# One mask product per score bank in a fused mixer, attention and experts kernel

## The chip, the cores and the metric

The kernel runs on one core of a Trainium2 chip. The metric is the device time of one execution in microseconds (us); lower is better. TensorE is called PE here, VectorE DVE, ScalarE ACT, GpSimd POOL and SyncE SP.

## The reference

The input is 8 batches of 512 tokens of width 256, in float32. Three parts follow each other.

- A gated mixer: layer norm, input projection to 2 x 512 columns, a causal convolution of four taps, SiLU, a gate, output projection.
- Causal self-attention with 16 heads of 16 columns, whose queries and keys are normalised per head.
- Four dense experts, each token weighted by its two best.

What the change touches is the attention's masked scores:

```
scores = jnp.einsum('bhqd,bhkd->bhqk', q, k) * HD ** (-0.5)
causal = jnp.tril(jnp.ones((T, T), bool))
scores = jnp.where(causal[None, None], scores, -jnp.inf)
attn = jax.nn.softmax(scores, axis=-1)
ao = jnp.einsum('bhqk,bhkd->bhqd', attn, v)
```

## The kernel before

The program has two blocks, one after the other. The first (to about 955 us of the span) does mixer and attention, the second the experts. The change lies in the first alone.

**Turns.** The first block runs in turns. A turn works on up to four batches at once: the mixer of batch b+2, the query, key and value products of b+1, the attention of b, and the tail of b-1. Turns 3 to 6 are one loop body with everything in it; those before and after lack parts. A turn has 40 slots: 8 pairs of heads with 5 slots each. Each engine runs its own instruction stream in program order, and the tables FRONT and ODD, written out by hand, say in which slot a piece of the mixer or of the output projection is issued. The last piece of the input projection is in slot 14, the SiLU in slot 17, the gate product in 19, the mixer's output projection from 22.

**Scores.** For each pair, PE computes the causal scores twice. `scores_for_max` (L958 to L967) makes them with queries in the partitions, into one of two banks `mx_bank`, and DVE takes row maxima from it (`maxima`, L764 to L774). The maxima are negated by DVE (L780, L782), turned by PE in the pair's second slot (`max_transposed`, L972), copied by ACT (L555) and written by a small DMA (L560) into two rows of `qS`. The pair's first score product waits for that DMA (L977). `scores` (L974 to L983) then makes the scores again with keys in the partitions and the maxima already subtracted, into one of two banks `st_bank`, and ACT takes the exponential of a whole bank into `pt` (L566). `values_summed` (L994) multiplies `pt` with the values.

**Units.** With 512 tokens a head has four row blocks of 128, and a causal block has 512, 384, 256 or 128 columns. A bank holds 512 columns, so a pair's eight blocks fill five banks ("units"): the full block of head 0, then 384 and 128 of head 0, the same two banks for head 1, and the two 256 blocks of both heads. Three of five banks hold two blocks. Each slot does one unit of each kind of score.

**Masks.** Every block has one diagonal square of 128 x 128. Its mask (-1e30 above or below the diagonal) is added on PE by a product of a bfloat16 identity with a bfloat16 mask (L966, L982), right behind its block's product, which is one pass over "float32r" operands. That is 8 mask products a pair for each kind of score.

`st_bank` and `mx_bank` are given back by semaphore counts of one per unit, and SP reloads `qS` and `kS` for a later pair (`stack`, L347 to L360) when the last unit's products are done.

Of the kernel before, what the change touches and what calls it, by code (L numbers as in the profile page):

```python
# [28 lines left out]
P = 128  # L29
# [99 lines left out]
def mixer_attention_experts(nc, d, scratch, out):  # L129
    B, T, D = d["x"].shape  # L130
# [11 lines left out]
    SR = 96  # L142
# [8 lines left out]
    with ExitStack() as ctx:  # L151
        def sem(name):
            return ctx.enter_context(nc.semaphore(name))
# [6 lines left out]
        with ExitStack() as first:  # L160
            def sb(name, shape, dt=F32):
                return first.enter_context(nc.sbuf_tensor(name, shape, dt))
# [3 lines left out]
            ident16 = sb("ident16", [P, P], BF16)  # L166
            mask_q = sb("mask_q", [P, P], BF16)
            mask_k = sb("mask_k", [P, P], BF16)
# [8 lines left out]
            at = {}  # L177
# [11 lines left out]
            u = sb("u", [P, NT, D])  # L189
# [27 lines left out]
            qS, kS = sb("qS", [P, SLOTS, 2, T], F32R), sb("kS", [P, SLOTS, 2, T], F32R)  # L217
# [37 lines left out]
            mx_full, mx_read = sem("mx_full"), sem("mx_read")  # L255
            st_full, exp_done = sem("st_full"), sem("exp_done")
# [20 lines left out]
            def units(descending):  # L277


                w = (lambda i: (i + 1) * P) if descending else (lambda j: (NT - j) * P)  # L280
                full, three, two, one = (3, 2, 1, 0) if descending else (0, 1, 2, 3)
                res = []
                for h in range(2):
                    res.append([(h, full, 0, w(full))])
                    res.append([(h, three, 0, w(three)), (h, one, w(three), w(one))])
                res.append([(0, two, 0, w(two)), (1, two, w(two), w(two))])
                return res

            MAX_UNITS, ST_UNITS = units(True), units(False)
            PU = NPAIR * UNITS  # L290
            pt_at = {}
# [31 lines left out]
            with nc.Block() as block:  # L323
# [558 lines left out]
                def _(pe):  # L882
                    mm = nc.tensor.matmul
# [9 lines left out]
                    def transposes(bank, sources):  # L893
                        for i, src in enumerate(sources):
                            last = nc.tensor.transpose(bank[:, i * P:(i + 1) * P], src, ident[:])
                        return last

                    pe.wait_ge(w_loaded, 16 * 2)
                    for m in range(2 * IC):
                        for c in range(KC):  # L900
                            last = mm(mx_bank[0][:, m:m + 1], win_f[:, c, m * P:(m + 1) * P], at["norm_b"][:, c:c + 1],
                                      start=(c == 0), stop=(c == KC - 1))
# [49 lines left out]
                    def qk_transposes(t, b, c):  # L952
# [2 lines left out]
                        bank = fb.wait_free(pe, t, f"qt{c}")  # L955
                        fb.now_full(transposes(bank, [qk_raw[:, i, c * P:(c + 1) * P] for i in range(NT)]), f"qt{c}")

                    def scores_for_max(b, pair, n):  # L958
                        s, k = pair % SLOTS, pair * UNITS + n
                        if n == 0:  # L960
                            pe.wait_ge(stacked[s], b * (NPAIR // SLOTS * 32) + (pair // SLOTS + 1) * 32)
                        pe.wait_ge(mx_read, b * PU + k + 1)
                        t = mx_bank[k % 2]
                        for h, i, c, w in MAX_UNITS[n]:
                            mm(t[:, c:c + w], qS[0:SR, s, h, i * P:(i + 1) * P], kS[0:SR, s, h, 0:w], start=True, stop=False)  # L965
                            last = mm(t[:, c + i * P:c + w], ident16[:], mask_q[:], start=False, stop=True)  # L966
                        last.then_inc(mx_full, 1)  # L967

                    def max_transposed(t, b, pair, slot_pair):
                        pe.wait_ge(nm_ready, 2 * (b * NPAIR + pair) + 2)  # L970
# [3 lines left out]
                    def scores(b, pair, n):  # L974
                        s, k = pair % SLOTS, pair * UNITS + n
                        if n == 0:
                            pe.wait_ge(rows[pair % 2], b * (NPAIR * 8) + (pair // 2 + 1) * 16)  # L977
                        pe.wait_ge(exp_done, b * PU + k + 1)
                        t = st_bank[k % 2]
                        for h, j, c, w in ST_UNITS[n]:  # L980
                            mm(t[:, c:c + w], kS[0:SR + 2, s, h, j * P:(j + 1) * P], qS[0:SR + 2, s, h, j * P:T], start=True, stop=False)  # L981
                            last = mm(t[:, c:c + P], ident16[:], mask_k[:], start=False, stop=True)  # L982
                        last.then_inc(st_full, 1)  # L983

                    def values_summed(t, b, g, use):
                        pe.wait_ge(exp_done, b * PU + (2 * g + 2) * UNITS + 2)
# [33 lines left out]
                    def turn(t, tail, att, nxt, qkv, mix):  # L1020
# [3 lines left out]
                        for slot in range(PU):  # L1024
                            p, n = slot // UNITS, slot % UNITS
                            if att is not None:
                                scores(att, p, n)
                            if of_pair(att, nxt, p + 2) is not None:
                                scores_for_max(*of_pair(att, nxt, p + 2), n)
# [500 lines left out]
```

## Time and profile before

| what | value |
|---|---|
| time, median of 3 runs | 1615.5 us (1615.43 to 1623.36) |
| profiled execution, its own time | 1624.05 us |
| its span in the trace | 1622.4 us |
| first block, mixer and attention | 0 to about 955 us of the span |
| PE busy, share of the span | 87% |
| mean granted PE clock over the span | 0.92 of full |

The time of the profiled execution is 8.5 us over the median and holds 1.65 us outside its span. Matmuls are pipelined and the ends of their records are modelled, so the cost of a product is best read from the distance between two starts.

### The profile page before, as it was taken

How to read it: one execution, taken by the hardware profiler on the slowest of the kernel's cores; microseconds unless marked ns; L12 is line 12 of the kernel's file. 1: busy time of each engine (PE TensorE's matmuls, PEld its weight loads, DVE VectorE, ACT ScalarE, POOL GpSimd, SP SyncE). 2: the span in 40 equal slices, each digit the busy share in tenths (PEclk: the TensorE clock that was granted, in tenths of full speed). 3: DMA queues.
4: the chain of work that ended last, by engine and by line, in shares of the span. 5: the costliest groups of instructions: out<-in, count | busy, mean ns of one | idle time of the engine just before them, and what ended most of it. 6: DMA issues, size and time to landing. Idle time of an engine off the chain costs nothing. (4 is left out here: it accounts for less than half of the span.)

```text
span 1622.4 us, 23129 instructions
## 1 busy us (share of the span) xinstructions
PE 1412.0 (87%) x8000; PEld 1098.9 (68%) x8000; DVE 814.0 (50%) x1974; ACT 637.7 (39%) x1108; POOL 260.0 (16%) x362
## 2 busy tenths in 40 slices
PE   5466989989898898989968639999999999999997
PEld 4244756667566675755645337979797979797986
DVE  5565857678676776766634224242423232323322
ACT  3041554546455463553534235151515151515140
POOL 4252315132241412413000000000000000000000
PEclk9676999999989999898988859999999999999999
DMA  2013122322323223232322051010101010101000
GB/s 80 14 41 103 66 89 83 118 77 81 107 78 109 85 70 105 81 107 68 111 63 84 9 204 37 1 40 1 39 0 39 0 39 0 39 0 39 5 10 13
DMA packets 47517, 94.67 MB, mean 58 GB/s; under 512 B 4304, under 2 KB 26064, under 8 KB 47056
## 3 DMA queue, kind: packets, MB, share of 16 engines
q1 hardware_dynamic: 42832, 80.61, 15.3%
q0 software_dynamic: 3456, 12.58, 2.6%
q8 instruction: 38, 0.62, 0.2%
q10 hardware_dynamic: 1152, 0.52, 0.1%
q14 instruction: 39, 0.32, 0.1%
HBM read 59.63 MB, written 33.55 MB: 57 GB/s over the span
## 5 line engine op out<-in xcount | busy, mean ns | idle before, releaser
L566 ACT ACTIVATE pt<-bank 128x512 f32<-128x512 f32 x320 | 190.3, 597 | 163.8 <-PE bank L982 159.1
L773 DVE TENSOR_REDUCE mxs<-bank 128x1 f32<-128x512 f32 (+2 forms) x384 | 183.2, 507 | 96.3 <-PE bank L966 89.9
L965 PE MATMUL bank<-kS,qS 96*128 96x512 f32 (+3 forms) x512 | 192.0, 419 | 33.4 <-DVE mxs L773 27.4
L981 PE MATMUL bank<-qS,kS 98*128 98x512 f32 (+3 forms) x512 | 183.1, 402 | 38.4 <-DMA qS<-nmT 37.8
L965 PEld LDWEIGHTS bank<-kS,qS 96*128 96x128 f32 x512 | 110.6, 216 | 41.5 <-DVE mxs L773 21.3
L981 PEld LDWEIGHTS bank<-qS,kS 98*128 98x128 f32 x512 | 105.4, 206 | 49.0 <-DMA qS<-nmT 39.0
L1249 ACT ACTIVATE exact<-bank 128x512 f32<-128x512 f32 x80 | 47.9, 599 | 202.6 <-PE bank L1448 199.5
L1347 DVE TENSOR_TENSOR h_l<-exact,h_h 128x512 fp32r<-128x512 f32 x80 | 55.1, 692 | 132.7 <-ACT h_h L1250 132.3
L966 PE MATMUL bank<-mask_q,ident 128*128 128x128 bf16 x512 | 119.0, 242 | 0.0
L982 PE MATMUL bank<-mask_k,ident 128*128 128x128 bf16 x512 | 116.9, 239 | 0.0
L1362 DVE SCALAR_TENSOR_TENSOR xr_sb<-bank,wts,xr_sb 128x192 f32<-128x192 f32 x128 | 47.5, 413 | 129.2 <-PE bank L1462 129.2
L1448 PE MATMUL bank<-h_h,e_l_l 128*128 128x512 f32 x256 | 101.4, 396 | 0.0
L1448 PE MATMUL bank<-h_h,e_l_h 128*128 128x512 f32 x256 | 101.1, 395 | 0.0
L1448 PE MATMUL bank<-h_l,e_l_h 128*128 128x512 f32 x256 | 100.8, 394 | 0.0
L994 PE MATMUL bank<-pt,v 128*32 128x512 f32 (+3 forms) x1024 | 91.8, 507 | 7.7 <-PEq L106 7.7
L1256 ACT ACTIVATE hidden<-bank 128x512 f32<-128x512 f32 x96 | 57.5, 599 | 103.6 <-PE bank L1448 103.6
L982 PEld LDWEIGHTS bank<-mask_k,ident 128*128 128x128 bf16 x512 | 51.6, 101 | 54.2 <-issue 40.0
L935 PE MATMUL bank<-wout,sz 128*128 128x256 f32 x256 | 70.9, 430 | 18.1 <-DVE sz L706 18.1
L1462 PE MATMUL bank<-e_down_sb,hidden 128*128 128x192 f32 x512 | 84.5, 326 | 0.0
L1462 PEld LDWEIGHTS bank<-e_down_sb,hidden 128*128 128x128 f32 x512 | 83.1, 190 | 0.1
L966 PEld LDWEIGHTS bank<-mask_q,ident 128*128 128x128 bf16 x512 | 52.5, 103 | 41.3 <-issue 14.0
L480 POOL TENSOR_TENSOR sz<-sz,xc 128x512 f32<-128x512 f32 x32 | 39.6, 1267 | 219.7 <-ACT xc L528 219.7
(220 smaller groups left out, 3022.8 us busy)
## 6 DMA issues: line engine op xcount, KB each, us to landing
qS<-q_dram SPq DMA_DIRECT2D x64, 256.0 KB
kS<-k_dram SPq DMA_DIRECT2D x64, 256.0 KB
x_sb<-in_x POOLq DMA_DIRECT2D x8, 512.0 KB, 7.4
x_dram<-u POOLq DMA_DIRECT2D x8, 512.0 KB, 3.5
xr_dram<-xc POOLq DMA_DIRECT2D x8, 512.0 KB, 4.5
q_dram<-zT_h SPq DMA_DIRECT2D x16, 256.0 KB
q_dram<-zT_l SPq DMA_DIRECT2D x16, 256.0 KB
k_dram<-sq SPq DMA_DIRECT2D x16, 256.0 KB, 2.7
```

What stands on the lines that cost most here:

```text
L566: activation(pt[:, k % PTS, :], st_bank[k % 2][:], ACT.Exp).then_inc(exp_done, 1)
L773: last = nc.vector.tensor_reduce(m[:, h * 4 + i:h * 4 + i + 1], t[:, c:c + w], AX.X, ALU.max)
L935: last = mm(bank[:, i * D:(i + 1) * D], sz[:, c, tok], wout[:, c, :], start=(c == 0), stop=(c == IC - 1))
L965: mm(t[:, c:c + w], qS[0:SR, s, h, i * P:(i + 1) * P], kS[0:SR, s, h, 0:w], start=True, stop=False)
L966: last = mm(t[:, c + i * P:c + w], ident16[:], mask_q[:], start=False, stop=True)
L981: mm(t[:, c:c + w], kS[0:SR + 2, s, h, j * P:(j + 1) * P], qS[0:SR + 2, s, h, j * P:T], start=True, stop=False)
L982: last = mm(t[:, c:c + P], ident16[:], mask_k[:], start=False, stop=True)
L994: last = mm(bank[32 * q:32 * (q + 1), j * P:T], v[:, j, h * CH + pair, :], pt[:, (pair * UNITS + n) % PTS, c:c + w], start=(j == 0), stop= ...
L1256: UB.now_moved(activation(hid[kind][:, m, :], t[:], ACT.Gelu), 2 + n)
L1347: tt(split_into[name][1][:, m, :], exact[:, k % 2, :], split_into[name][0][:, m, :].bitcast(F32), ALU.subtract).then_inc(lo_ready, 1)
L1448: last = mm(t[:], w, moving[source][v][:, c, :], start=(c == 0 and j == 0), stop=(c == chunks - 1 and j == 2))
L1462: last = mm(t[:, i * DO:(i + 1) * DO], hid[e][:, c, tok], w[:, c, :], start=(c == 0), stop=(c == HC - 1))
```

## The change

Both blocks of a bank are multiplied first, and one mask product then covers both diagonals. The second block of a bank no longer opens its own accumulation group (`start` is true only for the block at column 0). In the banks for the exponential the 128 block now comes ahead of the 384 block, so that their diagonals lie side by side (columns 0 and 128); in the banks for the maxima they already do (256 and 384). For the two 256 blocks the diagonals lie 256 columns apart, and the product writes two runs of 128 columns with a gap of 128. The mask is read twice by a zero step. Mask products of two-block banks go from two of 128 columns to one of 256; banks with one block stay as they are.

```diff
@@ units
-                    res.append([(h, three, 0, w(three)), (h, one, w(three), w(one))])
+                    if descending:
+                        res.append([(h, three, 0, w(three)), (h, one, w(three), w(one))])
+                    else:
+                        res.append([(h, one, 0, w(one)), (h, three, w(one), w(three))])
@@ new, ahead of scores_for_max
+                    def add_masks(t, unit, diagonal, mask):
+                        at = [diagonal(i, c, w) for _, i, c, w in unit]
+                        if len(at) == 1:
+                            return mm(t[:, at[0]:at[0] + P], ident16[:], mask[:], start=False, stop=True)
+                        step = at[1] - at[0]
+                        first = at[0] if step == P else 0
+                        both = t[:, first:first + 2 * step].rearrange("p (u c) -> p u c", u=2)[:, :, at[0] - first:at[0] - first + P]
+                        return mm(both, ident16[:], mask[:].unsqueeze(1).to_broadcast([P, 2, P]), start=False, stop=True)
@@ scores_for_max
                         for h, i, c, w in MAX_UNITS[n]:
-                            mm(t[:, c:c + w], qS[0:SR, s, h, i * P:(i + 1) * P], kS[0:SR, s, h, 0:w], start=True, stop=False)
-                            last = mm(t[:, c + i * P:c + w], ident16[:], mask_q[:], start=False, stop=True)
-                        last.then_inc(mx_full, 1)
+                            mm(t[:, c:c + w], qS[0:SR, s, h, i * P:(i + 1) * P], kS[0:SR, s, h, 0:w], start=(c == 0), stop=False)
+                        add_masks(t, MAX_UNITS[n], lambda i, c, w: c + w - P, mask_q).then_inc(mx_full, 1)
@@ scores
                         for h, j, c, w in ST_UNITS[n]:
-                            mm(t[:, c:c + w], kS[0:SR + 2, s, h, j * P:(j + 1) * P], qS[0:SR + 2, s, h, j * P:T], start=True, stop=False)
-                            last = mm(t[:, c:c + P], ident16[:], mask_k[:], start=False, stop=True)
-                        last.then_inc(st_full, 1)
+                            mm(t[:, c:c + w], kS[0:SR + 2, s, h, j * P:(j + 1) * P], qS[0:SR + 2, s, h, j * P:T], start=(c == 0), stop=False)
+                        add_masks(t, ST_UNITS[n], lambda j, c, w: c, mask_k).then_inc(st_full, 1)
```

## Rows read from the trace of the kernel before

**Rows 1.** The page: the span, and busy time by engine

```profile
span 1622.4 us, 23129 instructions
PE 1412.0 (87%) x8000; PEld 1098.9 (68%) x8000; DVE 814.0 (50%) x1974; ACT 637.7 (39%) x1108; POOL 260.0 (16%) x362
```

**Rows 2.** Windows, 200 to 900 us: window, length, busy (instructions) by engine, clock, DMA

```profile
200.00:900.00 700.00, 612.65 (x4080) 432.84 (x4079) 461.12 (x1119) 335.29 (x587) 163.49 (x222) 0.92 0.28 88
```

**Rows 3.** Groups of PE instructions, shapes apart: count, busy us, mean ns

```profile
L966 PE MATMUL bank<-mask_q,ident 128*128 128x128 bf16 x512 | 119.0, 242 | 0.0
L982 PE MATMUL bank<-mask_k,ident 128*128 128x128 bf16 x512 | 116.9, 239 | 0.0
```

**Rows 4.** Timeline of PE at full clock, 256-column blocks: start us, length us

```profile
433.96 0.28 PE L890 MATMUL bank<-wqkv_h,hT_l 128*128 128x256 f32 x1
434.08 0.28 PE L981 MATMUL bank<-qS,kS 98*128 98x256 f32 x1
434.20 0.23 PE L982 MATMUL bank<-mask_k,ident 128*128 128x128 bf16 x1
434.25 0.36 PE L981 MATMUL bank<-qS,kS 98*128 98x256 f32 x1
434.45 0.23 PE L982 MATMUL bank<-mask_k,ident 128*128 128x128 bf16 x1
```

**Rows 5.** The same timeline, the bank of a 384 and a 128 block

```profile
432.41 0.42 PE L965 MATMUL bank<-kS,qS 96*128 96x384 f32 x1
432.67 0.23 PE L966 MATMUL bank<-mask_q,ident 128*128 128x128 bf16 x1
432.71 0.31 PE L965 MATMUL bank<-kS,qS 96*128 96x128 f32 x1
432.86 0.23 PE L966 MATMUL bank<-mask_q,ident 128*128 128x128 bf16 x1
```

**Rows 6.** Timeline of PE at half clock, 256-column blocks

```profile
454.14 0.56 PE L981 MATMUL bank<-qS,kS 98*128 98x256 f32 x1
454.50 0.33 PE L982 MATMUL bank<-mask_k,ident 128*128 128x128 bf16 x1
454.59 0.56 PE L981 MATMUL bank<-qS,kS 98*128 98x256 f32 x1
```

**Rows 7.** The chain in order of time: the experts' gate, products of 4 columns

```profile
1051.61 3.47 PE bank L1429 x32
```

**Rows 8.** Windows of 5 us in a middle turn (columns as in rows 2)

```profile
495.00:500.00 5.00, 4.82 (x45) 2.93 (x37) 4.88 (x10) 1.92 (x4) 0.00 (x0) 1.00 0.30 84
500.00:505.00 5.00, 4.53 (x35) 3.80 (x34) 4.67 (x11) 4.19 (x7) 0.00 (x0) 1.00 0.16 34
```

**Rows 9.** What PE waited for, 200 to 900 us: total us, times, longest

```profile
PE bank L981 <- DMA qS<-nmT: 37.8, 15, 6.8
PE bank L965 <- DVE mxs L773: 18.7, 25, 3.9
```

**Rows 10.** Timeline around the SiLU of that turn; in brackets the idle time before

```profile
508.35 4.96 POOL L480 TENSOR_TENSOR sz<-sz,xc 128x512 f32<-128x512 f32 x4 [33.08 <-ACT xc L528]
514.07 2.73 DVE L706 SCALAR_TENSOR_TENSOR sz<-th,d,sz 128x512 f32<-128x512 f32 x4
516.93 3.55 PE L935 MATMUL bank<-wout,sz 128*128 128x256 f32 x8 [1.71 <-DVE sz L706]
```

**Rows 11.** Timeline: issue of a row DMA, and the product that waits for it

```profile
891.83 0.62 ACTq L560 DMA_DIRECT2D qS<-nmT  x1
897.82 0.50 PE L981 MATMUL bank<-qS,kS 98*128 98x512 f32 x1 [3.32 <-DMA qS<-nmT]
```

**Rows 12.** Timeline: the same wait at the end of two middle turns

```profile
447.64 0.50 PE L981 MATMUL bank<-qS,kS 98*128 98x512 f32 x1 [3.65 <-DMA qS<-nmT]
547.87 0.50 PE L981 MATMUL bank<-qS,kS 98*128 98x512 f32 x1 [1.93 <-DMA qS<-nmT]
```

**Rows 13.** Windows of 15 us behind these two waits (columns as in rows 2)

```profile
448.00:463.00 15.00, 15.00 (x82) 9.26 (x81) 9.98 (x29) 4.79 (x9) 9.10 (x13) 0.54 0.17 52
548.00:563.00 15.00, 13.35 (x89) 7.75 (x90) 10.30 (x30) 5.51 (x10) 9.45 (x15) 0.77 0.18 56
```

## The prediction, made before the changed kernel had run

> **What bounds the kernel now.** I read the page first, then windows, then the PE groups, and last the timeline of one turn beside PE's waits. The page says that PE is busy for 87% of the span [rows 1]. The change touches only the first block, and the windows show there what the page's mean hides: from 200 to 900 us PE is busy for 612.65 of 700 us, DVE for 461, ACT for 335 [rows 2]. So PE is the fullest engine, but it is also an in-order engine between two others, and its idle time is made of waits on them and on DMAs [rows 9]. A saving on PE shortens the turn only where PE itself sets the pace. I need two numbers: what a mask product costs PE, and what share of that reaches the end of a turn.
>
> **What a mask product costs.** There are 1024 of them, 512 of each kind [rows 3]. Their mean of 240 ns is no price, since ends are modelled; distances between starts are. A score product of 256 columns that follows another float32r product is followed after 0.12 us (434.08 to 434.20). The same product behind a mask takes 0.20 us (434.25 to 434.45), and from a mask to the next start it is 0.05 us [rows 4]. So one mask costs about 0.05 + 0.08 = 0.13 us, though its 128 columns need only 0.053: the 384 and the 128 block, both behind a mask, take 0.26 and 0.15 us [rows 5], so 256 columns are 0.11 us and 128 are about 0.055.
>
> Why the extra 0.08? Products of 4 columns with a 128 x 128 float32 weight load each follow each other every 3.47 / 32 = 0.108 us [rows 7], so such a load alone takes about 0.108 us. A score product's load starts when the mask product ahead of it starts, and 0.055 us of mask hide only half of it. At half clock the distances are 0.36 and 0.09 us [rows 6]; less the 0.213 that 256 columns then take, a mask costs 0.236 us, twice as much, as a load that runs at PE's clock would give. I take this reading. It has a consequence: a mask product of 256 columns (0.107 us) hides the next load, so it costs no more than one of 128.
>
> **The sum on PE.** The change removes one mask product in each two-block bank and widens the other.
> - Two blocks of 256: before 0.20 + 0.05 + 0.20 + 0.04 = 0.49 us. After 0.20 + 0.12 + 0.05 = 0.37. Saved 0.12.
> - 384 and 128 for the maxima: before 0.26 + 0.04 + 0.15 + 0.04 = 0.49. After, the 128 block loses its 0.08 of exposed load: 0.26 + 0.07 + 0.04 = 0.37. Saved 0.12.
> - 128 and 384 for the exponential, now in that order: the load of the 384 block lies behind a product of 128 columns and is half exposed again. 0.15 + (0.26 - 0.08 + 0.05) + 0.04 = 0.42. Saved 0.07.
>
> A pair has two, two and one bank of these for either kind: 0.12 x (2 + 2) + 0.07 x 2 = 0.62 us (the 256 bank comes once in each kind). Over 8 batches of 8 pairs that is 40 us at full clock. From the clock of 0.92 [rows 2] some pairs run at half clock and save double; I add 4 and have 44 us.
>
> The bounds: if the 0.08 is a fixed price for going from bfloat16 back to float32r and not a load, the wider mask costs its 0.055 in full, and every two-block bank saves 0.13 - 0.055 = about 0.07. That is 0.42 a pair, 27 us in all. Below that I see no ground in the rows: 384 products and 384 loads go away in any case. More than 44 us has no source either.
>
> The rest is at nothing: columns streamed stay the same, both semaphores still move once a bank, DVE's and ACT's reads are of the same size, and `pt` only has two blocks exchanged. No DMA or wait is added. A bank is handed over after a mask of 0.107 instead of 0.055 us, but the whole unit has ended earlier by more.
>
> One rule of the Trainium skill speaks against the change. PSUM — Partial Sum Buffer, section Specifications, says that any non-contiguous access pattern slows matmuls significantly, and the product over the two 256 blocks writes two runs with a gap. No row here shows a matmul with such a pattern. Its price by that rule is worked out among the rivals.
>
> **What reaches the end of a turn.** I walk through a middle turn, 8 pairs of 0.62 us, and place each pair by its score products in the timeline.
> - Pair 0 runs half of its time at half clock, behind a wait such as that at 447.64 [rows 12, 13], with PE back to back: it gives 0.9.
> - Pair 1 is back to back at full clock: 0.6.
> - Pair 2 ends in the window from 495 to 500 us, where DVE is at 4.88 of 5 us beside PE's 4.82, and in the next DVE is again ahead of PE [rows 8]. The convolution and the maxima queue there. Half passes: 0.3.
> - Pair 3 and the first slots of pair 4 lie beside a chain that PE only starts: POOL's product 4.96 us, then DVE's 2.73, then PE's output projection, which waits 1.71 us for it [rows 10]. A faster PE waits longer: 0.
> - The rest of pair 4 and pair 5: 1.6 pairs, back to back: 1.0.
> - Pair 6 ends in the wait for the maxima's row DMA. From its issue to the product that waited it took 6.0 us [rows 11] where a slot that holds nothing but two two-block banks takes PE 2 x 0.49 us, so that three such slots don't cover it. What PE gains behind that issue is waited away: 0.
> - Pair 7 has waits on DVE's maxima [rows 9]: half, 0.3.
>
> That is 3.1 us of 5.3 a turn, 59%. Six batches run in such turns: 19 us. The attention of the last two batches runs with little or nothing of the mixer beside it, and the row DMA holds most of its pairs (15 such waits, 37.8 us [rows 9]): 2 us each. Together 23 us.
>
> The profiled execution took 1624.05 us, span 1622.4 and 1.65 around it; the sum makes it 1601. Against the median of 1615.5, which is 8.5 lower, it is **1592.5 us**, 1.4% faster. A measurement of this kernel can tell about 0.5%, 8 us, from no change.
>
> **The rivals.**
> - *As above*, 23 us, with 15 to 31 for shares that pass a little less or more: 1585 to 1600. Chance 0.50.
> - *The wider mask costs its columns.* 27 us on PE at 59% are 16: 1599.5. For it: the rows never show a mask longer than 128 columns. Against it: the 0.108 us of rows 7. Chance 0.14.
> - *Nearly all passes*, since DVE's and ACT's work is itself released by PE and moves up with it: 40 to 44 us, 1572 to 1576. Against it: the 1.71 and 3.65 us waits [rows 10, 12], which are of other engines' making. Chance 0.11.
> - *Little passes.* Only pairs 1 and 5 do, 1.0 us in each of 8 batches: 1607.5, no change to speak of. For it: DVE at 97% of a window [rows 8]. Chance 0.08.
> - *The gapped write is slow.* If the 128 such products ran at half pace, each would take 0.107 us longer, 14 us on PE and 8 at the end: about 1600. This is the page's rule made a number. Only at 0.2 us more each would the change become unmeasurable. Chance 0.07.
> - *The clock ends it, slower than before.* The 3.65 us wait at the end of one turn is followed by 15 us at a granted clock of 0.54, the 1.93 us wait of the next by 15 us at 0.77 [rows 12, 13]. PE goes between 1.2 and 2.4 GHz. If the pairs ahead get faster and the DMA doesn't, the short waits turn into long ones. A batch that falls from 0.77 to 0.54 loses 0.23 x 15 = 3.5 us, and one that starts a fresh stretch of some 14 us at half clock loses 7. Three fresh stretches eat the 23 us, and from five on (35 - 23 = 12 us) the kernel is slower by over 0.5%; with one in six of the eight batches it ends at 1592.5 + 42 = 1634.5. Chance 0.10, of it 0.07 slower.
>
> **The numbers.** Faster by over 0.5%: 0.50 + 0.14 + 0.11 + 0.05 of the gapped write = 0.80. Within 0.5%: 0.08 + 0.02 + 0.03 of the clock = 0.13. Slower 0.07. The range goes from 1577, which leaves out the better part of "nearly all passes", to 1612, which takes in "little passes": about 1 in 5 is left outside. The likeliest case alone is 1585 to 1600.
>
> **What the changed profile would show.** L966 and L982 (under new line numbers) have 320 products each, 192 of them of 256 columns. In a two-block bank at full clock the second block of 256 starts 0.20 us behind the first, its mask 0.12 behind that, and the next float32r product after the wide mask is followed as if there had been no exposed load; were it still 0.08 late, the switch reading is right. The gapped mask must be no longer than the joined one. PE's waits on the row DMA, on `sz` and on the maxima grow by some 15 us in all. I am wrong if the mean clock of 200 to 900 us falls below 0.90, or if PE's waits grow by the whole saving.

## The result and the profile after

| | before | changed |
|---|---|---|
| median of 15 runs each, one chip | 1619.3 us | 1607.57 us (1600.97 to 1613.69) |
| ratio, 95% interval | | 0.993 (0.991 to 0.9951) |
| the changed kernel again, another chip, 12 runs | 1623.68 us | 1616.38 us |
| ratio, 95% interval | | 0.9956 (0.9938 to 0.9975) |
| profiled execution, its own time | 1624.05 us | 1607.7 us |

The change makes the kernel 11.7 us faster on one chip and 7.3 on another, 0.4 to 0.7%. I had forecast 23 us and 1.4%. The direction was right; the size was off by a factor of two or more.

The page of the changed kernel:

```profile
span 1605.6 us, 22361 instructions
PE 1383.3 (86%) x7616; PEld 1077.1 (67%) x7616; DVE 811.9 (51%) x1974; ACT 633.6 (39%) x1108; POOL 262.6 (16%) x362
```

PE has 384 products fewer than in [rows 1], as it should. The groups of PE instructions, shapes apart (count, busy us, mean ns, idle before):

```profile
L969 PE MATMUL bank<-mask_q,ident 128*128 128x256 bf16 x192 | 57.6, 300 | 0.0
L969 PE MATMUL bank<-mask_k,ident 128*128 128x256 bf16 x192 | 56.9, 296 | 0.0
L965 PE MATMUL bank<-mask_q,ident 128*128 128x128 bf16 x128 | 31.3, 245 | 0.0
L965 PE MATMUL bank<-mask_k,ident 128*128 128x128 bf16 x128 | 30.7, 240 | 0.0
```

These are the 2 x 320 mask products expected, against the 2 x 512 of [rows 3]. The timeline of PE at full clock (start us, length us; x2 are the two blocks of a bank) shows the price of all three kinds of bank:

```profile
429.55 0.48 PE L978 MATMUL bank<-kS,qS 96*128 96x256 f32 x2
429.87 0.28 PE L969 MATMUL bank<-mask_q,ident 128*128 128x256 bf16 x1
429.91 0.36 PE L893 MATMUL bank<-wqkv_h,hT_h 128*128 128x256 f32 x1
...
431.35 0.53 PE L993 MATMUL bank<-qS,kS 98*128 98x128 f32 x2
431.72 0.28 PE L969 MATMUL bank<-mask_k,ident 128*128 128x256 bf16 x1
431.76 0.48 PE L978 MATMUL bank<-kS,qS 96*128 96x384 f32 x2
432.08 0.28 PE L969 MATMUL bank<-mask_q,ident 128*128 128x256 bf16 x1
432.20 0.27 PE L984 MATMUL bank<-ident,nm 128*16 128x128 f32 x1
```

Each of these banks follows a mask. Two blocks of 256 take 0.32 us to the mask and 0.04 more to the next start, 0.36; 128 and 384 for the exponential take 0.37 + 0.04 = 0.41. Before, each took 0.49 [rows 4]. The forecast was 0.37 and 0.42.

The bank of 384 and 128 for the maxima shows what the forecast missed. It too takes 0.32 us to its mask, but the next start comes 0.12 us later, not 0.04, because the turning of the negated maxima (a transpose, `nm`) follows. Before, the same pair of products in the trace was 0.06 us apart:

```profile
437.36 0.23 PE L966 MATMUL bank<-mask_q,ident 128*128 128x128 bf16 x1
437.42 0.27 PE L972 MATMUL bank<-ident,nm 128*16 128x128 f32 x1
```

So ahead of a transpose the wide mask pays for its extra columns: 0.067 us became 0.120 in the median of all such places. Ahead of a score product or a product of the query and key projection it stayed at 0.04 us. Of 110 banks of 384 and 128 for the maxima that ran at full clock and without idle time, 73 are followed by a transpose.

Over all banks that ran at full clock and without idle time, from a bank's first start to the next product's, the saving is about 0.09 us for 384 and 128 of the maxima, 0.10 for their two 256 blocks, 0.08 for 128 and 384 of the exponential and 0.13 for its two 256 blocks. That is 2 x 0.09 + 0.10 + 2 x 0.08 + 0.13 = 0.57 us a pair, 36 us in 64 pairs, and more where the clock is half. The product over two separated diagonals is as fast as the one over joined ones: the median distance from the mask to the next start is 0.04 us for both ahead of a score product, and 0.12 for both ahead of a transpose.

The saving is there on PE. At the end there is less of it. PE's waits from 200 to 900 us (total us, times, longest):

```profile
PE bank L978 <- DVE mxs L776: 44.1, 41, 12.5
PE bank L993 <- DMA qS<-nmT: 24.0, 12, 4.4
PE bank L929 <- ACT xc L531: 13.0, 6, 3.2
PE bank L938 <- DVE sz L709: 9.6, 6, 1.7
```

Waiting for the maxima's bank rose from 18.7 to 44.1 us [rows 9]. Waiting for the row DMA fell from 37.8 to 24.0 in this execution; in the second profile of the same kernel it is 39.0 (of the maxima 39.8).

**Where in a turn.** To see where time went I cut each turn at PE's own products and took the mean of five turns (second to sixth batch of the attention), in us. The cuts are the first score product of slots 0, 15, 25 and 35, the gate's first product (it waits for the SiLU), and the mixer's output projection (it waits for `sz`).

```
stretch                 before  changed  changed, again
slot 0  to slot 15       41.4    40.3     40.3
slot 15 to gate          10.1    10.2     10.2
gate    to output proj.   8.8     8.8      8.8
output proj. to slot 25   8.0     7.9      7.3
slot 25 to slot 35       24.8    23.6     24.9
slot 35 to next slot 0    8.0     7.6      8.0
turn                    101.1    98.3     99.5
```

The second execution is on another chip and shows how far one profile can be trusted: the first stretch repeats to 0.1 us, the one from slot 25 on varies by more than the change moves it. The 19 us around the SiLU, from slot 15 to the output projection, don't move at all.

**What took the saving.** The last thing to compare is the stretch from 160 us, about where the attention begins, to the first product of the experts. The table has when that product starts, PE's idle time before it (single waits over 0.15 us), the part of it that ended with DVE giving back the maxima's bank, and the time in which PE's clock was granted at half, in us. The rows with a store or a lighter DVE are pairs of runs described below.

| beside it | | experts start | PE idle | on the maxima | at half clock |
|---|---|---|---|---|---|
| nothing | before | 962.9 | 102.4 | 25.3 | 151.0 |
| | changed | 946.3 | 115.6 | 49.8 | 158.2 |
| | changed, again | 957.4 | 126.6 | 45.2 | 155.7 |
| early store | without | 957.4 | 94.1 | 11.8 | 159.1 |
| | with the change | 938.7 | 114.1 | 22.9 | 143.8 |
| light DVE | without | 958.8 | 99.7 | 19.8 | 167.3 |
| | with the change | 935.6 | 113.2 | 29.9 | 154.3 |
| both | without | 938.0 | 85.6 | 7.5 | 156.8 |
| | with the change | 920.6 | 104.8 | 16.9 | 132.6 |

Each line is one execution. In all five comparisons PE idles 13 to 24 us more with the change, and 9 to 25 us of that are waits for the maxima. The time at half clock goes both ways. Time at half clock does half the work, so the first comparison closes as 16.6 us earlier + 13.2 more idle + 3.6 for the clock = 33 us less work on PE, and the second as 5.5 + 24.2 + 2.4 = 32, near the 36 read from the starts.

### The profile page after: what moved, and what is told of

It reads as the page before. It is cut to its first block and busy times, and to the rows that moved or that the text cites. A ratio compares the mean times of both kernels' runs of the same rounds, so it can differ in the third digit from the quotient of the medians.

```text
span 1605.6 us, 22361 instructions
## 1 busy us (share of the span) xinstructions
PE 1383.3 (86%) x7616; PEld 1077.1 (67%) x7616; DVE 811.9 (51%) x1974; ACT 633.6 (39%) x1108; POOL 262.6 (16%) x362
## 5 line engine op out<-in xcount | busy, mean ns | idle before, releaser
L978 PE MATMUL bank<-kS,qS 96*128 96x512 f32 (+3 forms) x512 | 165.1, 386 | 56.7 <-DVE mxs L776 51.6
L993 PE MATMUL bank<-qS,kS 98*128 98x512 f32 (+3 forms) x512 | 166.0, 387 | 24.9 <-DMA qS<-nmT 24.0
L978 PEld LDWEIGHTS bank<-kS,qS 96*128 96x128 f32 x512 | 92.3, 212 | 67.8 <-DVE mxs L776 41.3
L993 PEld LDWEIGHTS bank<-qS,kS 98*128 98x128 f32 x512 | 93.9, 204 | 39.9 <-DMA qS<-nmT 25.9
L1005 PEld LDWEIGHTS bank<-pt,v 128*32 128x32 f32 x1024 | 33.7, 124 | 62.2 <-issue 54.6
L938 PEld LDWEIGHTS bank<-wout,sz 128*128 128x128 f32 x256 | 53.3, 217 | 30.7 <-DVE sz L709 14.1
L1312 DVE SCALAR_TENSOR_TENSOR xf_l<-bank,n_w_sb,xf_h 128x512 fp32r<-128x512 f32 x16 | 11.4, 746 | 121.3 <-ACT xf_h L1250 121.3
L573 ACT ACTIVATE oTs<-bank 128x512 f32<-128x512 f32 x32 | 19.1, 598 | 129.2 <-PE bank L1005 129.2
```

The source lines that it names most:

```text
L938: last = mm(bank[:, i * D:(i + 1) * D], sz[:, c, tok], wout[:, c, :], start=(c == 0), stop=(c == IC - 1))
L1005: last = mm(bank[32 * q:32 * (q + 1), j * P:T], v[:, j, h * CH + pair, :], pt[:, (pair * UNITS + n) % PTS, c:c + w], start=(j == 0), stop= ...
```

## The experiments

All ratios are to the kernel before on the same chip, with 95% intervals. Three explanations are tried. Theory A: DVE, held up by the landing of a store, took the saving back. Theory B: PE's granted clock took it. Theory C: DVE's own work took it.

**1, 2: the store of the residual earlier.** In the changed kernel DVE is held by a DMA, and PE by DVE. The timeline of the changed kernel at slot 24 of a middle turn:

```profile
518.28 0.23 PE L965 MATMUL bank<-mask_k,ident 128*128 128x128 bf16 x1
518.89 0.26 DVE L793 RECIPROCAL rc<-bank 128x16 f32<-128x16 f32 x1 [8.16 <-DMA xr_dram<-otok]
519.59 0.74 DVE L776 TENSOR_REDUCE mxs<-bank 128x1 f32<-128x384 f32 x2
520.38 0.50 PE L978 MATMUL bank<-kS,qS 96*128 96x512 f32 x1 [1.87 <-DVE mxs L776]
```

DVE waited 8.16 us for the store of the tail's residual to land, because it is about to overwrite `otok`. The maxima are queued behind that wait on DVE, and PE's next product for the maxima is queued behind them. In the kernel before, the same wait cost DVE 53.3 us in seven turns (first line), in the changed one 59.2 (second):

```profile
DVE rc L790 <- DMA xr_dram<-otok: 53.3, 7, 11.6
```

```profile
DVE rc L793 <- DMA xr_dram<-otok: 59.2, 7, 14.0
```

I moved that store on SP ahead of the stores of the keys, in both kernels:

```diff
@@ store_qk, for c in range(4)
+                            if c == 2 and tail is not None:
+                                store_xr(t, tail)
                             fb.wait_moved(sp, t, f"qt{c}")
@@ turn of SP, ahead of the loads and the reloads of that slot
+                            if p == 3 and qkv is not None:
+                                store_qk(t, qkv, tail)
+                            elif p == 3 and tail is not None:
+                                store_xr(t, tail)
@@ turn of SP, behind them
-                            if p == 3 and tail is not None:
-                                store_xr(t, tail)
```

> The kernel before, with one thing changed: SP issues the store of the residual (xr_dram<-otok) ahead of the stores of the keys, instead of behind them and behind the reload of qS and kS. Theory A (the saving was taken back by DVE, which sits behind this store's landing for 53 us in all and then hands the maxima bank back late): before the change PE waited behind it only in some turns (0.3 to 3.6 us each), so the gain here is small, 0 to 6 us, ratio 0.996 to 1.000. Rival B (the saving went to the clock, whose mean over the first 955 us fell from 0.89 to 0.87) and rival C (DVE's own work is the bound): no change, 1.000.

> The changed kernel with the same early store. Theory A: the wait of 1.7 to 2.4 us on the maxima in the pair after the output projection, new in six turns, goes away, and so some 10 us more than in the changed kernel: ratio to before 0.985 to 0.988. Rivals B and C: the same as the changed kernel, 0.993.

Measured: the kernel before with it 0.9884 (0.9852 to 0.9916), 1610.71 us; the changed kernel with it 0.9835 (0.9804 to 0.9866), 1601.74 us. DVE's waits for the store are down to 0.7 and 1.1 us in the two profiles. Moving the store brings 1.2% to the kernel before, where I had expected up to 0.4%, and the change still brings only 9.0 us on top of it. So this wait was a limit of both kernels, not what took the saving back: theory A falls as stated. The move has a price too: PE's waits for the reload of `kS` rise from 2.7 us to 12.3 in the kernel before and from 1.7 to 11.4 in the changed one, one of them 9 to 10 us long. DVE's wait for the store showed in the trace of before, had I looked at what DVE waits for and not at PE alone.

**3, 4: more and less mask work.**

```diff
@@ e3, kernel before, both kinds of score (shown for the maxima), behind the loop over the blocks
+                        if len(MAX_UNITS[n]) == 2:
+                            last = mm(t[:, c + i * P:c + w], ident16[:], mask_q[:], start=False, stop=True)
@@ e4, changed kernel, both kinds (shown for the maxima)
-                        add_masks(t, MAX_UNITS[n], lambda i, c, w: c + w - P, mask_q).then_inc(mx_full, 1)
+                        if len(MAX_UNITS[n]) == 1:
+                            last = add_masks(t, MAX_UNITS[n], lambda i, c, w: c + w - P, mask_q)
+                        last.then_inc(mx_full, 1)
```

> The kernel before with a third mask product, over the second block once more, in every bank of two blocks (384 products more, the masked entries become -2e30; nothing is left out). At 0.13 us each this is 50 us more of PE, the mirror image of the change. If PE sets the pace for most of the turn and only the saving met other limits (A), 59% or more passes: 30 to 50 us slower, ratio 1.018 to 1.03. If PE's pace matters for under a third of the time in either direction (C), 12 to 16 us: 1.008 to 1.010.

> The changed kernel without any mask product in banks of two blocks (the masks of six of a pair's eight blocks are left out). It takes a further 384 products of 0.12 us off PE, 46 us. If limits of other engines already took the first saving (A or C), at most 30% passes: ratio to before 0.984 to 0.989. If the clock took it (B), or if the pass share were what I forecast, 59% passes: 0.975 to 0.978.

Measured: with the extra mask 1.0011 (0.9981 to 1.0042), without masks 0.9898 (0.9864 to 0.9933). The extra mask was cheaper than I wrote: in its timeline a mask behind a mask adds 0.05 to 0.07 us, not 0.13. Its weight load is also the shorter one: the records of the kernel before have 0.10 us for it and 0.21 for a score product's. So it is some 25 us more of PE, and the time doesn't show them; neither band I had named, 1.008 to 1.010 or 1.018 to 1.03, was met. Without masks some 46 us (my estimate, 384 x 0.12) come off PE beyond the change, and the time falls by 0.3 to 0.6% against the changed kernel's two ratios. Neither direction passes more than a third. PE's waits for the maxima follow the work taken off, in single profiles from 160 us to the experts: 23.2 us with the extra mask, 25.3 before, 49.8 and 45.2 changed, 55.3 without masks. The clock moved too. Windows from 200 to 900 us (PE, PEld, DVE, ACT, POOL busy, then the granted clock), first with the extra mask, then without masks:

```profile
200.00:900.00 700.00, 623.48 (x4401) 448.59 (x4399) 460.62 (x1112) 334.27 (x583) 164.56 (x222) 0.93 0.28 87
```

```profile
200.00:900.00 700.00, 583.49 (x3497) 407.75 (x3495) 465.26 (x1138) 335.94 (x605) 164.66 (x222) 0.88 0.28 88
```

With more to do, PE had 0.93 of its clock, with less 0.88; before it was 0.92 [rows 2]. In the slots from 0 to 15 the kernel without masks took 41.1 us, more than the changed kernel's 40.3, and 7.2 us of them were at half clock against 3.1. So part of what this kernel takes off PE comes back through the clock. For the change itself the runs don't show that: on the one chip where the clocks of both kernels are on record, the mean over the runs is 0.920 before (17 runs) and 0.919 changed (12 runs).

**5, 6: the two halves.** The change on the banks for the maxima alone, and on those for the exponential alone (the other kind's lines are as before).

> The change on the banks for the maxima alone; the banks for the exponential as before. PE price read from starts: 0.36 us a pair, 23 us in all, against 0.26 a pair and 17 us for the other half. If each half brings its share of the measured 0.7%, ratio 0.996. If the gain sits in one half, the other shows 1.000 and this one 0.993.

> The change on the banks for the exponential alone, with the 128 block ahead of the 384 block; the banks for the maxima as before. By its share of the PE price (17 of 40 us) ratio 0.997; if the gain sits in this half, 0.993.

Measured: 0.994 (0.991 to 0.997) and 0.9957 (0.9927 to 0.9987). Both halves bring something, the whole change (0.993 and 0.9956) no more than one of them: within these intervals one can't tell whether the gains add. PE's waits for the maxima are 33.3 and 38.8 us in the two profiles, between 25.3 before and 45 to 50 with both halves.

**7, 8, 11, 12: holding the clock up.** Filler products into a free bank, ahead of three waits of PE:

```diff
+                    def keep_warm(t, n):
+                        for i in range(n):
+                            mm(t[:], win_h[:, 0, 0:P], win_h[:, 0, 0:T], start=True, stop=True)
@@ gate and out_proj (there for k == 0 and i == 0): the bank first, then
+                        keep_warm(bank, 6)
                         pe.wait_ge(silu_done, b + 1)
@@ scores, n == 0: behind the wait for exp_done
+                            if pair in (0, NPAIR - 1) or isinstance(b, int) and b >= B - 2:
+                                keep_warm(t, 6)
                             pe.wait_ge(rows[pair % 2], b * (NPAIR * 8) + (pair // 2 + 1) * 16)
```

> The kernel before with filler products (6 of 512 columns, 0.233 us each, into a bank that is free and is overwritten behind them) ahead of three waits of PE: for the SiLU, for the gated sz, and for the maxima's row DMA at pairs 0 and 7 and at every pair of the last two batches. Nothing is left out; 264 products are added, 61 us if nothing covered them. Theory B (the clock gives and takes): the granted clock rises to 0.925 to 0.935 from 0.915, and the time falls in spite of the added work, ratio 0.985 to 0.998. Rival (the clock follows but doesn't matter, waits and DVE rule): clock up or not, the time is the same or longer, 1.000 to 1.015.

> The changed kernel with the early store of the residual and the same filler products. Theory B: clock up from 0.921 to 0.93 or more and 5 to 20 us faster than the early store alone had it (0.9835): 0.972 to 0.980. Rival: no faster than 0.9835.

> The changed kernel with the filler products that raised the clock of the kernel before to 0.942 and left its time at 0.998. Theory B (the clock took part of the saving): with the clock held up the change brings more than 0.7%, so 0.985 to 0.988 here. Rival (the filler only replaces the clock's loss by its own): 0.991 to 0.993.

> No mask products in the banks of two blocks (left out, as before in the run without masks) and the filler products on top. Without filler this kernel spent 197 us between 160 and 930 us at half clock against 142 of the changed kernel, and gave 0.9898 at a clock of 0.90. Theory B: the clock returns to 0.93 and the time falls to 0.975 to 0.982. Rival: other engines and DMAs hold the turn, 0.987 to 0.992.

| kernel with filler | clock over the run | ratio | without filler |
|---|---|---|---|
| before | 0.937 to 0.947 | 0.9981 (0.9952 to 1.0009) | 1 |
| changed | 0.929 to 0.936 | 0.9991 (0.9966 to 1.0016) | 0.993, 0.9956 |
| without masks | 0.917 to 0.927 | 0.9977 (0.9957 to 0.9997) | 0.9898 |
| changed, early store | 0.937 to 0.941 | 0.9837 (0.9792 to 0.9882) | 0.9835 |

The clock follows as theory B says: the kernel before goes from about 0.915 to 0.942. The time doesn't. The filler costs 264 x 0.233 = 61 us of PE. In the kernel before it fills some 30 us of waits, and 71 us less at half clock give back 36; for the two kernels with less mask work it costs more than it gives. With filler the three kernels, some 80 us of PE work apart by these estimates, lie within 0.2%. The first run lay between the two expectations. The changed kernel and the one without masks came out slower than both of theirs (0.991 to 0.993 and 0.987 to 0.992 for the rival), and only the one with the early store met the rival's. Theory B as a way to more speed falls. Since the filler added work as well as clock, these runs don't measure what the clock alone is worth.

From run to run time and clock go together. Over the 93 runs of the kernel before that have a clock on record, on three chips, the correlation is -0.84, and 0.01 of clock goes with 12 us. That is between executions of one program, so it doesn't say which is the cause.

**9, 10: lighter DVE.** In the dense slots DVE was at 4.88 of 5 us [rows 8]. Two of the convolution's taps are applied to 8 columns only, and the rest of them is left out:

```diff
-                                last = stt(xc[:, m, :], xi[:, m, j:j + T], w, xc[:, m, :], ALU.mult, ALU.add)
+                                n = T if j < 2 else 8
+                                last = stt(xc[:, m, 0:n], xi[:, m, j:j + n], w, xc[:, m, 0:n], ALU.mult, ALU.add)
```

> The kernel before with less work on DVE in the dense slots: two of the convolution's four taps are applied to 8 columns only (the rest of these two taps is left out), 8 products of 0.7 us less a turn. Theory C (DVE's own work is what took the saving back in the dense stretch) says nothing on this one alone; by the stage table PE is behind DVE there for 0.2 us a turn, so 0 to 3 us faster, ratio 0.998 to 1.000.

> The changed kernel with the same lighter DVE. Theory C: with DVE out of the way the change brings more than its 0.7%: the distance to the light kernel before grows to 1.0 to 1.3%. Rivals (clock, DMA landings and the SiLU chain): the distance stays at 0.7%.

Measured: 0.9937 (0.9909 to 0.9964) and 0.984 (0.9802 to 0.9878). The lighter DVE alone brings 0.6%, where I had expected 0 to 0.2%: DVE's work was a limit of the kernel before as well. The change brings 13.9 us or 0.9 to 1.0% here, with an uncertainty of about 0.5%, so theory C isn't told from its rivals. In the stretch from slot 0 to 15 the change now takes 41.3 to 39.2 us, 2.1, where with the full DVE it took 1.1. PE's waits in that stretch are 0.2 us against 1.0. But part of the 2.1 is clock: time at half clock fell from 4.9 to 2.7 us there, which is 1.1 us of work, and with the full DVE from 4.1 to 3.1.

**13, 14, 15: both, and the change once more.**

> The kernel before with both the early store of the residual and the lighter DVE (two of four convolution taps applied to 8 columns only, the rest of them left out). If the two gains add (1.2% and 0.6%), ratio 0.982.

> The changed kernel with both. Theory A and C (the store's landing and DVE's work in the dense slots together took the saving back): the distance to the kernel without the change is 1.3% or more, so ratio 0.969 or less. Rival (SiLU chain, row DMA and clock hold the turn anyway): 0.7 to 1.0% of distance, 0.972 to 0.975.

> The changed kernel once more, on the chip of the two others. 0.993 as measured first, between 0.991 and 0.995.

Measured: 0.9862 (0.9837 to 0.9888), 0.9776 (0.9733 to 0.9818) and 0.9956, the last just outside what I expected. Store and light DVE together bring less than their sum (0.982). The change brings 13.6 us, 0.9%, again with an uncertainty of about 0.5%. That distance is what the rival said, though both kernels are slower than either side had them: with store and DVE out of the way the change still gives about 1%. In the changed one of the two, PE's waits from 200 to 900 us are these:

```profile
PE bank L994 <- DMA qS<-nmT: 33.8, 16, 5.7
PE bank L979 <- DVE mxs L777: 15.6, 26, 1.4
PE bank L930 <- ACT xc L531: 13.0, 6, 3.2
PE bank L979 <- DMA kS<-k_dram: 12.6, 4, 10.1
```

The waits for the maxima are down from 44.1 to 15.6 us; those for the row DMA, the SiLU and the reload of `kS` are the rest. In the slots from 0 to 15 the change gives 1.5 us here (40.7 to 39.2) and 1.4 with the early store alone (41.0 to 39.6), so the 2.1 with the light DVE isn't repeated. The stretches around the SiLU are 8.9 and 9.0 us with the change and 9.1 and 9.0 without.

What the change brings, by what is beside it:

| beside it | without | with the change | difference |
|---|---|---|---|
| nothing | 1619.3 | 1607.6 | 11.7 us |
| nothing, second chip | 1623.7 | 1616.4 | 7.3 |
| early store | 1610.7 | 1601.7 | 9.0 |
| light DVE | 1614.7 | 1600.8 | 13.9 |
| early store and light DVE | 1600.6 | 1587.1 | 13.6 |
| filler | 1624.2 | 1622.4 | 1.8 (one chip, two occasions; by ratios none) |

The changed kernel with the early store, 0.9835, is faster than both kernels and leaves nothing out.

## Why the prediction was wrong

**What bounds the kernel**: that PE is fullest and that its saving counts only where it sets the pace was right. I read the waits of PE alone. DVE's wait of 53.3 us for the store was in the same trace, and moving the store was worth 1.2%, more than the whole change.

**The price of a mask**: right for a narrow one, and about right in the sum, with one term too high. The forecast's consequence, that a mask of 256 columns costs no more than one of 128, holds where a product with 128 columns of float32r weights follows: a bank of two 256 blocks took 0.36 us, and would have taken some 0.42 had its columns been paid in full. It doesn't hold ahead of a transpose, where the mask costs its 0.053 us more. The forecast took 0.04 us behind every bank, although the last mask of [rows 5] is itself followed by a transpose. So the bank of 384 and 128 for the maxima saves 0.09 us on average and not 0.12, and the 40 us at full clock were 36. At half clock two 256 blocks for the exponential went from 0.91 to 0.67 us, 0.24 saved for 0.13, and about one bank in ten ran at half clock, which makes some 40 us in all (an estimate) for the forecast's 44. The rival of the dearer mask is right ahead of transposes and out for the rest. The rival of the gapped write is out.

Two readings of the forecast need a correction. The 0.236 us of a mask at half clock was set against 0.13 that had been worked out in another way; on one basis it is 0.24 against 0.14, less than twice. That a load runs at PE's clock is nevertheless so: the products of 4 columns follow each other after 0.112 us at full and 0.213 at half clock (medians). And one sign I named was badly chosen: the product behind a wide mask is still followed late (429.91, the next start 0.21 us on). That doesn't decide for a fixed price of the switch, since the mask's start comes only 0.04 us ahead of the product's at either width; only the sum over the bank tells, and it was 0.36 us and not 0.42.

**What reaches the end**: this step failed. I let 59% of a middle turn's saving pass, and 23 of 44 us in all; of 36 to 40 us, 7.3 to 11.7 came through, a fifth to a third. What the runs showed in its place: PE's waits grew by 13 and 24 us in the two profiles, most of all those for DVE to give back the maxima's bank (25.3 us before, 49.8 and 45.2 after). I had named some 15 us more of waits as a sign, but let DVE hold back only half of pair 2 and half of pair 7. By its terms:

- A middle turn was to give 3.1 us. It gave 2.8 in one profile and 1.6 in the other.
- Pairs 0 to 2 were to give 1.8 of these. The stretch gave 1.1, in both profiles. PE's waits there rose from 0.2 to 1.0 us (0.6 in the second profile), and with the light DVE the same stretch gave 2.1, about 1.1 of it through the clock. That points to DVE's own work, which I had let count in the third pair only, but it doesn't prove it.
- Pair 3 and the first slots of pair 4 at nothing: right, 10.1 + 8.8 us before and 10.2 + 8.8 after.
- The rest of pair 4 and pair 5 were to give 1.0. Slot 25 to 35, with pair 6 in it, gave 1.2 in one profile and nothing in the other. The new 1.87 us wait at slot 24 is in neither pair's account: what PE gains ahead of the store's landing is waited away there.
- Pair 7 was to give 0.3. From slot 35 on it was 0.4 in one profile and nothing in the other.
- The last two batches were to give 4 us. From their first score product to the first product of the experts it was 200.3 us before and 200.4 after, 205.3 in the second profile. One wait of 12.5 us for the maxima, behind a store that DVE waited 14.0 us for, stands there. With the early store the change gave 8.4 us in this stretch (205.5 to 197.1), and 5.6 with the light DVE as well (202.1 to 196.5), so here the store's landing may well have taken what I had forecast; with 5 us between two executions of one kernel that isn't shown.
- The clock was priced as a rival, not in the sum, and that was nearly right: 7.2 us more at half clock in one profile and 4.7 in the other are 3.6 and 2.4 us of work. The rival's sign, a mean clock under 0.90 from 200 to 900 us, didn't come; it was 0.92.

The direction was right, and the first median, 1607.6 us, lies between the stated 1577 and 1612. That is no credit to the walk through the turn: "little passes", which had a chance of 0.08 at 8 us, is nearer to the 7.3 and 11.7 us than the 23 of the likeliest case. In the medians the gain is less than the 16.6 us of the first profile, since that execution of the kernel before was 5 us above its median.

What stays open: why DVE gives the maxima's bank back late. The store's landing is a part of it, since with the store moved the change adds 11 us to these waits and not 20 to 25; DVE's own work may be another, but the intervals of 0.5% overlap. No experiment held the clock without adding work to PE. Nor was a shorter row DMA tried, or a third bank for the maxima, which might let PE run further ahead of DVE.

## What to carry to other kernels

Count what comes off an engine from distances between starts, and then ask at each hand-over who would be late next: for the fullest of several coupled in-order engines, a fifth to a third of the saving reached the end here. Read the distance to the next start at every kind of place where the changed instruction stands, and not at the best one. Read the waits of every engine and not only of the one that is changed; a wait of a neighbour for an old DMA can be worth more than the work saved. A large saving that leaves the changed engine idler can cost it clock, as the kernel without masks showed; the change itself hardly did. Before a loss is put down to the clock, compare it up to the same event in both traces and in more than one execution.

## What the runs showed of the hardware

A bfloat16 product of 128 columns between float32r products of this kernel costs 0.12 to 0.13 us, more than twice its columns. My reading is that the next float32r weight load, about 0.11 us, starts only with it. One of 256 columns costs the same ahead of such a product, and 0.053 us more ahead of a transpose (0.120 us to the next start for 0.067). One behind another bfloat16 product costs 0.05 to 0.07 us. Writing two runs of 128 columns with a gap of 128 costs nothing extra. Products of 4 columns, each with a 128 x 128 float32 load, follow each other after 0.112 us at full clock and 0.213 at half.

The granted clock went with PE's work where that changed a lot: over whole runs 0.915 to 0.920 in the kernel before, 0.926 with extra masks, 0.942 with filler, 0.900 without masks. With the change alone it was 0.919 to 0.922. The higher clock with filler brought no time, because the filler used it up.
